# A gate stage whose first pair is multiplied without operand sums, and whose last two pairs are interleaved

## The chip, the cores and the metric

The kernel runs on one NeuronCore of a Trainium2 chip. The metric is the device time of one execution in microseconds (us). TensorE (PE) multiplies, VectorE (DVE) and ScalarE (ACT) prepare operands and take results, GpSimd (POOL) and SyncE (SP) mostly issue DMAs. Each engine works through its own list of instructions; semaphores join the lists.

## The reference

Two residual branches over 2048 tokens of 1024 features, in float32:

```python
# 1: gated MLP, rank-16 adapters chosen by sequence; H = 1024, F = 2752
lora = lambda base, v, A, B: base + 0.5 * einsum(B[idx], einsum(A[idx], v))
act  = silu(lora(x @ W_gate.T, x, A_gate, B_gate)) * lora(x @ W_up.T, x, A_up, B_up)
x    = x + lora(act @ W_down.T, act, A_down, B_down)
# 2: linear layer plus the top 2 of 8 rank-16 experts, by routed gates
gates = top-2 softmax of (x @ Wr.T + 5 * one_hot(language))
x     = x + x @ W.T + 2 * einsum(x @ A.T, gates, B)
```

## The kernel before

The tokens are done in two halves of 1024, each half as two chunks of 512 columns. A half passes three stages: GATE (22 pairs of 128-row tiles of the stacked gate and up weights; pair 0 is the tail of the features and the rank projection), DOWN (12 pairs, in three groups over the depth: 4, 4 and 3 pairs of tiles of `act`) and OUT (5 pairs; pair 0 holds experts and router).

**A pair is seven products.** A pair is a 2x2 block product (two halves of the depth by two chunks or tiles), and it is done by the Strassen-Winograd scheme: seven block products, numbered 1, 2, 5, 6, 7, 4, 3, in place of eight. Products 1, 2, 7 and 4 take a block of weights as it is; 5, 6, 7 and 3 need sums of weight blocks (`weight_sum`, four a pair, the one of 7 written over the block), and 5, 6, 7 and 4 need sums of x blocks (`x_sum`), made once for each half and stage. The operand of product j on the x side is called region j.

**A product is twelve matmuls.** Float32 is carried as a rounded part (hi) and a rest (lo): three passes (hi hi, lo hi, hi lo) over four slices of the depth, each matmul 128x512 (nine in DOWN's third group). ACT rounds the weights of each product (`round_w`), DVE subtracts to get the rest (`split_w`), four steps ahead of PE: after product n, both engines' `ahead` prepares step n+4 in a ring of four (`WRING`). The x regions are rounded and split once a stage (`round_x`, `split_x`; for DOWN `round_v`, `split_v`, by `V_STEPS`). Raw weight tiles land in four slots of `stage`, loaded by SP once `slot_free` allows it; a pair takes two slots.

**Results.** The products of a pair meet in the PSUM banks a to d and `ex`. ACT copies bank a aside (`keep`), DVE adds the parts together (`take_v`, `take_c`, `take_b`, `take_d`, `act0`, `act1`). The adapters enter as short matmuls behind the products, ("L", pair, quarter): in GATE, L(0,*) has no matmul and only marks where pair 0's results are taken, L(1,11) is the first adapter term of pair 1, and so on; they need `ranks` (masked on ACT by `mask_ranks`, rounded by `round_ranks`, split on DVE by `split_ranks`) and the adapter weights `lbw` (`round_lb`, `split_lb`). `make_t` sums the tiles of `act` to the variants that DOWN reads; they go through DRAM (`act_dram`) and are read back by SP's `load_v`.

**Order.** Nothing is scheduled at run time: `schedule(stage)` and `down_schedule()` write out the order of the products, and every engine's code walks that list, doing its part of an entry before it goes to the next. In before, GATE starts with pairs 0 and 1 (products 1 and 2 of both, then 5, 6, 7 in turn), then runs pair by pair, and its last pair is done alone, 5, 6, 3, 7, 4. DOWN starts with two pairs at a time (a duo); its adapter projection L(0,0) (`ldown_part`, 32 matmuls into `ex` that read the regions 1, 5, 2 and 3 and the adapter that `split_ad` writes into `ranks`) stands behind products (0,6) and (1,6).

Of the kernel before, what the change touches and what calls it, by code (L numbers as in the profile page):

```python
# [9 lines left out]
KH = KT // 2  # L10
# [39 lines left out]
def schedule(stage):  # L50


    def products(*of):
        return [("P", p, j) for p, j in of]
# [19 lines left out]
    for p in range(3, last):  # L74
# [9 lines left out]
def down_schedule():  # L84
# [3 lines left out]
    for g in range(len(GROUPS)):  # L88
        for duo in range(2):
# [14 lines left out]
            if g == 0 and duo == 0:  # L104
                at += head(1, 2) + both(5, 6) + [("L", g, 0)] + both(7, 4, 3)
# [36 lines left out]
assert all(len(order) == 4 * n for order, n in zip(SUM_ORDER, PAIRS))  # L142
# [47 lines left out]
V_STEPS = ({1: (-7, -6), 2: (-5, -4), 5: (-1, 0), 6: (1, 2), 3: (3, 4), 7: (5, 6), 4: (7, 8)},  # L190
# [29 lines left out]
PREPARE = ({(0, 2): 6, (1, 2): 7, (1, 5): 4, (1, 6): 3}, {}, {(1, 1): 6, (1, 5): 7, (1, 2): 4, (1, 6): 3})  # L220
V_PIECES = ({1: 0, 2: 4, 5: 8, 6: 10, 7: 12, 4: 14, 3: 16}, {}, {1: 0, 5: 4, 2: 6, 6: 10, 7: 12, 4: 14, 3: 16})
VS = 18
# [3 lines left out]
REGION = {1: 0, 2: 1, 5: 2, 6: 3, 7: 4, 4: 5, 3: 6}  # L226
ROUTE_STEPS = 11
# [25 lines left out]
def sum_no(half, stage, p, j):  # L253
    return 4 * (sum(PAIRS) * half + sum(PAIRS[:stage])) + SUM_ORDER[stage].index((p, j)) + 1


def pair_split(half, stage, p):

    return max(step_no(half, stage, p, j) for j in range(1, 8)) + 1
# [5 lines left out]

def v_before(half, stage):
    return VS * (2 * half + (stage == OUT))

# [25 lines left out]
def cond_resid_kernel(nc, x_t, w_gu, w_down, a_gu, b_gu, a_down, b_down, w_out, a_exp, b_exp, w_route,  # L294
                      adapter_of, language_of, identity, seq_scale, expert_no, out):
    with ExitStack() as ctx:
# [136 lines left out]
        def bank_b(p):  # L433
            return ex[:, 0, :] if p == 1 else bc[:, 0, :]
# [22 lines left out]
        t_made = sem("t_made")  # L457
        v_in = {j: sem(f"v_in{j}") for j in REGION}
# [66 lines left out]
        def output_complete(eng, half, st, p, which):  # L525

            if p >= FIRST_LORA[st]:
# [13 lines left out]
        def slot_free(eng, half, tile):  # L541
# [6 lines left out]
            eng.wait_ge(w_ready, pair_split(of, st, (t - (0, T_DOWN, T_OUT)[st]) // 2))  # L548
# [3 lines left out]
        def _(pool):  # L552
# [55 lines left out]
            for half in range(HALVES):  # L608
                for i in range(FT // 2):
                    for j in (1, 5, 2, 3, 7, 6, 4):  # L610
# [3 lines left out]
                for k, js in ((7, (7, 4)), (5, (5, 6)), (6, (2, 3))):  # L614
# [29 lines left out]
        def _(sp):  # L644
# [65 lines left out]
            for half in range(HALVES):  # L710
# [27 lines left out]
                load_v(half, 0, 7)  # L738
                load_v(half, 0, 4)
# [28 lines left out]
                sp.wait_ge(v_ready, VS * (2 * half + 2))  # L768
# [36 lines left out]
        def _(pe):  # L805
            def x_operand(j, part, k):
                return xv[part][:, REGION[j], k, :]

            def bank_free(half, st, p, j):
# [7 lines left out]
                if j == 1 and (p >= 2 or (st == GATE and half)):  # L817
                    pe.wait_ge(a_read, g - 1 if p != 0 else g)
                elif j == 2 and (p >= 2 or (st == GATE and half)):
                    pe.wait_ge(c_read, g - 1 if p != 0 else g)  # L820
                elif j == 5 and p == 1:
                    if st == GATE and half:
                        pe.wait_ge(expert_read, 2 * half)
                elif j == 5 and g:
# [35 lines left out]
            def ldown_part(half, g):  # L860
# [6 lines left out]
                else:  # L867
                    pe.wait_ge(tail_sum, CHUNKS * (half + 1))
# [22 lines left out]
            def product(half, st, p, j):  # L891
# [15 lines left out]
            def rank_term(half, p, which):  # L907
# [6 lines left out]
                if which == 22:  # L914
                    pe.wait_ge(v_read, pair_no(half, GATE, p) + 1)
# [4 lines left out]
            def expert_term(half, q, which):  # L920
# [3 lines left out]
                if which == 22:  # L924
                    pe.wait_ge(v_read, pair_no(half, OUT, q) + 1)
# [77 lines left out]
        def _(sc):  # L1003
# [3 lines left out]
            def round_w(half, st, p, j):  # L1007
# [5 lines left out]
                if j in (1, 2, 4):  # L1013
                    tile_arrived(sc, half, f2 if j == 4 and st != DOWN else f1)
# [856 lines left out]
```

## Time and profile before

| | |
|---|---|
| median of 3 runs (lowest to highest) | 1652.44 us (1651.47 to 1652.53) |
| the profiled execution's own time | 1655.33 us |
| span of its profile | 1653.7 us |
| PE busy | 1596.6 us, 97%, 6904 matmuls |
| DVE busy | 1167.4 us, 71% |
| ACT busy | 666.5 us, 40% |
| mean granted TensorE clock | 0.987 of full speed |

The span is the time between the first and the last instruction of one profiled execution; the busy times are shares of it. The share of PE counts a matmul as busy until its modelled end, so a stall is better seen as time between the starts of matmuls. A row of the timeline gives the start, the duration, the instruction, and in square brackets how long the engine stood idle before it and what released it.

### The profile page before, as it was taken

How to read it: one execution, taken by the hardware profiler on the slowest of the kernel's cores; microseconds unless marked ns; L12 is line 12 of the kernel's file. 1: busy time of each engine (PE TensorE's matmuls, PEld its weight loads, DVE VectorE, ACT ScalarE, POOL GpSimd, SP SyncE). 2: the span in 40 equal slices, each digit the busy share in tenths (PEclk: the TensorE clock that was granted, in tenths of full speed). 3: DMA queues.
4: the chain of work that ended last, by engine and by line, in shares of the span. 5: the costliest groups of instructions: out<-in, count | busy, mean ns of one | idle time of the engine just before them, and what ended most of it. 6: DMA issues, size and time to landing. Idle time of an engine off the chain costs nothing.

```text
span 1653.7 us, 19727 instructions
## 1 busy us (share of the span) xinstructions
PE 1596.6 (97%) x6904; PEld 1305.4 (79%) x6904; DVE 1167.4 (71%) x1810; ACT 666.5 (40%) x1094; POOL 143.9 (9%) x234
## 2 busy tenths in 40 slices
PE   6999999999999999989999999999999999999999
PEld 5788888888877888777877888888888778877777
DVE  7776666666695868787596666666667869687864
ACT  5543333333452424344355433333334425243532
POOL 4011000010001000000200001101100100000011
PEclk9999999999999999999999999999999999999999
DMA  5235333333454534223723343333335544433154
GB/s 195 69 118 217 114 106 105 106 105 112 156 202 154 202 89 153 90 90 134 157 64 104 106 168 106 110 113 107 110 112 189 186 164 151 128 113 119 65 139 73
DMA packets 99780, 210.99 MB, mean 128 GB/s; under 512 B 9794, under 2 KB 42818, under 8 KB 99682
## 3 DMA queue, kind: packets, MB, share of 16 engines
q1 hardware_dynamic: 79104, 147.48, 27.0%
q0 software_dynamic: 20576, 62.25, 11.9%
q8 instruction: 56, 0.92, 0.2%
q14 instruction: 42, 0.34, 0.1%
q10 hardware_dynamic: 2, 0.00, 0.0%
HBM read 152.54 MB, written 60.03 MB: 129 GB/s over the span
## 4 chain that ended last, share of the span: by engine, by line
PE 80%; DVE 12%; issue 3%; ACT 2%; DMA 2%; SPq 1%; DVEq 0%; ACTq 0%
PE chain L903 32%; PE cd L903 12%; PE bc L903 11%; PE chain L855 11%; PE bc L855 4%; PE cd L855 4%; DVE xv_lo L1326 3%; PE ex L873 3%; DVE wv_lo L1326 2%; DVE xr L1332 2%; DVE xr L1329 1%; DMA stage<-w_down 1%; PE bc L917 1%; DVE xb L1329 1%; PE cd L917 1%
## 5 line engine op out<-in xcount | busy, mean ns | idle before, releaser
L903 PE MATMUL chain<-xv_hi,wv_hi 128*128 128x512 f32 x864 | 342.8, 397 | 26.6 <-ACT xb L1005 13.5
L1326 DVE TENSOR_TENSOR wv_lo<-stage,wv_hi 128x512 fp32r<-128x512 f32 (+1 forms) x312 | 210.0, 675 | 224.1 <-ACT wv_hi L1005 223.8
L903 PE MATMUL chain<-xv_lo,wv_hi 128*128 128x512 f32 x864 | 340.7, 394 | 0.0
L903 PE MATMUL chain<-xv_hi,wv_lo 128*128 128x512 f32 x864 | 340.1, 394 | 0.0
L1005 ACT ACTIVATE wv_hi<-stage 128x512 fp32r<-128x512 f32 (+1 forms) x312 | 192.4, 618 | 346.6 <-PE cd L903 98.5
L1326 DVE TENSOR_TENSOR wv_lo<-sums,wv_hi 128x512 fp32r<-128x512 f32 (+1 forms) x234 | 158.3, 676 | 137.6 <-ACT wv_hi L1005 137.5
L1005 ACT ACTIVATE wv_hi<-sums 128x512 fp32r<-128x512 f32 (+1 forms) x234 | 144.1, 618 | 251.4 <-PE chain L855 105.2
L903 PEld LDWEIGHTS chain<-xv_hi,wv_hi 128*128 128x128 f32 x864 | 164.6, 191 | 66.8 <-ACT xb L1005 17.5
L1005 ACT ACTIVATE xb<-chain 128x512 f32<-128x512 f32 x171 | 101.7, 595 | 243.1 <-PE chain L903 141.2
L903 PEld LDWEIGHTS chain<-xv_hi,wv_lo 128*128 128x128 f32 x864 | 164.6, 190 | 35.1
L903 PEld LDWEIGHTS chain<-xv_lo,wv_hi 128*128 128x128 f32 x864 | 164.7, 191 | 34.0
L855 PE MATMUL chain<-xv_hi,wv_hi 128*128 128x512 f32 x352 | 140.0, 398 | 12.7 <-DVE xr L1329 7.2
L855 PE MATMUL chain<-xv_hi,wv_lo 128*128 128x512 f32 x352 | 139.1, 395 | 0.0
L855 PE MATMUL chain<-xv_lo,wv_hi 128*128 128x512 f32 x352 | 139.0, 395 | 0.0
L903 PE MATMUL cd<-xv_hi,wv_hi 128*128 128x512 f32 x320 | 125.2, 391 | 1.1 <-DVE xr L1329 1.1
L903 PE MATMUL cd<-xv_lo,wv_hi 128*128 128x512 f32 x320 | 124.8, 390 | 0.0
L903 PE MATMUL cd<-xv_hi,wv_lo 128*128 128x512 f32 x320 | 124.7, 390 | 0.0
L903 PE MATMUL bc<-xv_hi,wv_hi 128*128 128x512 f32 x312 | 122.2, 392 | 0.0
L903 PE MATMUL bc<-xv_lo,wv_hi 128*128 128x512 f32 x312 | 121.8, 390 | 0.0
L903 PE MATMUL bc<-xv_hi,wv_lo 128*128 128x512 f32 x312 | 121.6, 390 | 0.0
L1329 DVE TENSOR_TENSOR xr<-xr,chain 128x512 f32<-128x512 f32 x96 | 65.5, 682 | 39.5 <-PE chain L855 39.0
L1326 DVE TENSOR_TENSOR xv_lo<-xv_lo,xv_hi 128x1024 fp32r<-128x1024 f32 (+1 forms) x70 | 92.6, 1323 | 0.0
(150 smaller groups left out, 2470.4 us busy)
## 6 DMA issues: line engine op xcount, KB each, us to landing
stage<-w_gu SPq DMA_DIRECT2D x86, 512.0 KB, 4.5
xv_lo<-act_dram SPq DMA_DIRECT2D x28, 1024.0 KB, 8.0
act_dram<-xr POOLq DMA_DIRECT2D x92, 256.0 KB, 2.3
stage<-w_down SPq DMA_DIRECT2D x16, 1024.0 KB, 6.6
act_dram<-xb POOLq DMA_DIRECT2D x62, 256.0 KB, 2.3
xv_lo<-act_dram SPq DMA_DIRECT2D x14, 768.0 KB, 4.5
xb<-lb_dram SPq DMA_DIRECT2D x132, 64.0 KB, 4.3
xr<-x_t SPq DMA_DIRECT2D x32, 256.0 KB, 6.7
```

What stands on the lines that cost most here:

```text
L855: mm = nc.tensor.matmul(bank_of(DOWN, p, j), wv[w][:, n % WRING, k * P:(k + 1) * P], x_operand(j, a, k), start=opens and k == 0 and (w, a) ...
L873: mm = nc.tensor.matmul(ex[:, 0, :], ad_tile(k, j), x_operand(j, a, k), start=(j, k, a) == (1, 0, HI), stop=(j, k, a) == (3, steps - 1, LO))
L903: mm = nc.tensor.matmul(out_bank, wv[w][:, n % WRING, k * P:(k + 1) * P], x_operand(j, a, k), start=opens and first, stop=last, skip_group ...
L917: nc.tensor.matmul(bank, lbw[0:96, f * 2 * P + c * P:f * 2 * P + (c + 1) * P], ranks[0:96, 2 * c + f, :], start=False, stop=True, skip_gro ...
L1005: return nc.scalar.activation(dst, src, ACT.Copy, **kw)
L1326: return nc.vector.tensor_tensor(dst, whole, high.bitcast(F32), ALU.subtract)
L1329: return nc.vector.tensor_tensor(dst, one, other, ALU.add)
L1332: return nc.vector.tensor_tensor(dst, one, other, ALU.subtract)
```

## The change

1. **GATE's pair 0** is multiplied by eight plain products, numbered 8 to 15, with no operand sums: a block of weights by a block of x each (regions 1, 2, 0 and 3; region 0 is the plain x block that region 7 is later made of, and it stands in region 7's place until then). Their results are copied out by DVE (`take_plain`).
2. **GATE's pairs 1 and 2** are done side by side behind it, so that the regions 5, 6, 7 and 4 are first read by (1,5), (1,6), (1,7) and (1,4). The ranks are masked, rounded and split later in the list: at (2,6), (1,7) and (2,7).
3. **GATE's last two pairs**, 20 and 21, are interleaved. Pair 21's bank b becomes `ex`. One block of pair 20 is copied aside by ACT (`b12_kept`); the last `act1` and `make_t` of pair 20 move to DOWN's steps 1 to 3, those of pair 21 to steps 12 and 13.
4. **DOWN**: L(0,0) moves behind all fourteen products of the first duo; the reads of the x regions on SP and the splits (`V_STEPS`) are earlier by one to three steps; rounding and splitting the adapters of DOWN move to steps 9 and 10.
5. **Tile slots** come free when a pair's last weight sum is made and its last raw block is split, no longer after the split of product 3.
6. **DOWN's end and OUT**: the splits of OUT's region 1 go one to a step (17 to 20), the sums and splits of region 5 to steps 21 to 27, and two of region 2's four splits from DOWN's step 27 to OUT's (1,1). `split_h` goes ahead of `take_v(2)`. The sums and the split of GATE's region 5 for the next half leave OUT's end.

The core of the diff:

```diff
     if stage == GATE:
-        at = products((0, 1), (0, 2), (1, 1), (1, 2), (0, 5), (1, 5), (0, 6), (1, 6), (0, 7)) + terms(0, 11, 22)
-        at += products((1, 7), (0, 4)) + terms(0, 21)
-        at += products((1, 4), (0, 3)) + terms(0, 12) + products((2, 1), (1, 3), (2, 2), (2, 5), (2, 6))
-        at += terms(1, 11, 22, 21, 12) + products((2, 7), (3, 1)) + [("TAIL", 2, 0)] + products((2, 4), (3, 2))
-        at += terms(2, 11, 22, 21) + products((2, 3)) + terms(2, 12)
+        at = products((0, 8), (0, 9), (1, 1), (1, 2), (0, 10), (0, 11), (0, 12)) + terms(0, 21)
+        at += products((0, 13), (0, 14), (0, 15), (2, 1)) + terms(0, 22)
+        at += products((2, 2), (1, 5), (2, 5), (1, 6), (2, 6)) + terms(0, 11, 12) + products((1, 7), (2, 7), (1, 4), (2, 4))
+        at += terms(1, 11, 22, 21)
+        at += products((1, 3)) + terms(1, 12) + products((3, 1)) + [("TAIL", 2, 0)] + products((2, 3))
+        at += terms(2, 11, 22, 21, 12) + products((3, 2))
...
+    if stage == GATE:
+        p, q = last - 1, last
+        at += products((p, 5), (q, 1), (p, 6), (q, 2), (q, 5), (p, 7)) + terms(p, 11, 22) + products((q, 6), (p, 4))
+        at += terms(p, 21) + products((q, 7), (p, 3)) + terms(p, 12) + products((q, 4)) + terms(q, 11, 22, 21)
+        return at + products((q, 3)) + terms(q, 12)
...
             if g == 0 and duo == 0:
-                at += head(1, 2) + both(5, 6) + [("L", g, 0)] + both(7, 4, 3)
+                at += head(1, 2) + both(5, 6, 7, 4, 3) + [("L", g, 0)]
...
-V_STEPS = ({1: (-7, -6), 2: (-5, -4), 5: (-1, 0), 6: (1, 2), 3: (3, 4), 7: (5, 6), 4: (7, 8)},
+V_STEPS = ({1: (-8, -7), 2: (-6, -5), 5: (-4, -3), 6: (-1, 0), 7: (1, 2), 4: (4, 5), 3: (7, 8)},
...
-PREPARE = ({(0, 2): 6, (1, 2): 7, (1, 5): 4, (1, 6): 3}, {}, {(1, 1): 6, (1, 5): 7, (1, 2): 4, (1, 6): 3})
+PREPARE = ({(1, 1): 0, (1, 2): 3, (0, 12): 5, (0, 14): 6, (2, 1): 7, (1, 5): 4}, {}, {(1, 1): 6, (1, 5): 7, (1, 2): 4, (1, 6): 3})
...
 def pair_split(half, stage, p):
 
-    return max(step_no(half, stage, p, j) for j in range(1, 8)) + 1
+    return max(step_no(half, stage, p, j) for j in (1, 2, 5, 6, 7, 4, *PLAIN) if (p, j) in STEP[stage]) + 1
...
-            eng.wait_ge(w_ready, pair_split(of, st, (t - (0, T_DOWN, T_OUT)[st]) // 2))
+            p = (t - (0, T_DOWN, T_OUT)[st]) // 2
+            eng.wait_ge(w_ready, pair_split(of, st, p))
+            if (st, p) != (GATE, 0):
+                eng.wait_ge(sum_ready, sum_no(of, st, p, 3))
...
-                        if (p, j) == (0, 1):
-                            split_x(half, OUT, 2, 2)
-                            split_x(half, OUT, 2, 3)
+                        if (p, j) in ((0, 1), (1, 1)):
+                            split_x(half, OUT, 2, 2 * p)
+                            split_x(half, OUT, 2, 2 * p + 1)
```

The first place is DVE's list at GATE's start, where `wv_lo<-stage` is the split of a raw weight block (or `wv_lo<-sums` that of a weight sum), `sums<-` a weight sum, `xr<-xr` an x sum and `xv_lo<-xr` an x split. Before, behind the splits of the first four steps:

```order
L1329 TENSOR_TENSOR sums<-stage 128x512 [waits rank_ready]
L1332 TENSOR_TENSOR xr<-xr 128x2x512 [waits x_in1_1,x_in1_0,v_ready,x_in0_1,x_in0_0]
L1326 TENSOR_TENSOR wv_lo<-sums,wv_hi 128x512 [waits w_hi]
L1332 TENSOR_TENSOR xr<-xr 128x2x512 [waits x_in1_3,x_in1_2,v_ready,x_in0_3,x_in0_2]
L1326 TENSOR_TENSOR xv_lo<-xr,xv_hi 128x1024 [waits v_hi] x2
L1329 TENSOR_TENSOR sums<-stage 128x512 [waits stage_in3]
L1332 TENSOR_TENSOR sums<-sums,stage 128x512 [waits sum_ready,stage_in0]
```

And now, where the third split of the row `x3` is that of (2,1), step 10, the first to read a tile of pair 2:

```order
L1375 TENSOR_TENSOR wv_lo<-stage,wv_hi 128x512 [waits w_hi] x3
L1378 TENSOR_TENSOR sums<-stage 128x512 [waits stage_in3]
L1381 TENSOR_TENSOR xr<-xr 128x2x512 [waits x_in1_1,x_in1_0,v_ready,x_in0_1,x_in0_0]
L1381 TENSOR_TENSOR xr<-xr 128x2x512 [waits x_in1_3,x_in1_2,v_ready,x_in0_3,x_in0_2]
L1375 TENSOR_TENSOR xv_lo<-xr,xv_hi 128x1024 [waits v_hi] x2
L1375 TENSOR_TENSOR wv_lo<-stage,wv_hi 128x512 [waits w_hi]
L1378 TENSOR_TENSOR sums<-stage 128x512 [waits stage_in1]
L1375 TENSOR_TENSOR wv_lo<-sums,wv_hi 128x512 [waits w_hi]
L1381 TENSOR_TENSOR sums<-sums,stage 128x512 [waits sum_ready,stage_in2]
L1381 TENSOR_TENSOR xr<-xr 128x2x512 [waits v_ready,t_ready,x_in1_5,x_in1_4]
L1381 TENSOR_TENSOR xr<-xr 128x2x512 [waits v_ready,t_ready,x_in1_7,x_in1_6]
```

The x sums of region 5, and all weight sums, now stand behind the split of (2,1); before, they stood behind the splits of pair 0's and pair 1's raw blocks.

The second place is DVE's list early in DOWN, where `xr<-xr,chain` takes a product's result out of a bank, `xv_lo<-xv_lo` splits a region of DOWN and `ranks<-xb,ranks` splits the adapter for L(0,0). Before:

```order
L1326 TENSOR_TENSOR wv_lo<-stage,wv_hi 128x512 [waits w_hi]
L1332 TENSOR_TENSOR sums<-stage,sums 128x512 [waits stage_in0]
L1326 TENSOR_TENSOR xv_lo<-xv_lo,xv_hi 128x1024 [waits down_v_hi]
L1726 MEMSET xb 128x512
L1326 TENSOR_TENSOR ranks<-xb,ranks 128x4x32 [waits ad_hi]
L1326 TENSOR_TENSOR ranks<-xb,ranks 128x4x32 x4
L1329 TENSOR_TENSOR xr<-xr,chain 128x512 [waits acc_in2,product_done]
L1326 TENSOR_TENSOR wv_lo<-stage,wv_hi 128x512 [waits w_hi]
L1332 TENSOR_TENSOR sums<-stage,sums 128x512 [waits stage_in2]
L1326 TENSOR_TENSOR xv_lo<-xv_lo,xv_hi 128x1024 [waits down_v_hi]
```

And now, behind the last split of a region of that group:

```order
L1375 TENSOR_TENSOR xv_lo<-xv_lo,xv_hi 128x1024 [waits down_v_hi]
L1805 MEMSET ranks 128x4x64
L1806 MEMSET ranks 128x4x128
L1807 MEMSET xb 128x512
L1378 TENSOR_TENSOR xr<-xr,chain 128x512 [waits acc_in1,product_done]
L1375 TENSOR_TENSOR wv_lo<-stage,wv_hi 128x512 [waits w_hi]
L1375 TENSOR_TENSOR ranks<-xb,ranks 128x4x32 [waits ad_hi]
L1375 TENSOR_TENSOR ranks<-xb,ranks 128x4x32 x4
L1378 TENSOR_TENSOR xr<-xr,chain 128x512 [waits acc_in3,product_done]
```

The splits of the regions 7 and 4 came behind the adapter's splits before; now all of the group's regions are split ahead of them.

## Rows read from the trace of the kernel before

**Rows 1.** The page's first line: the span.
```profile
span 1653.7 us, 19727 instructions
```
**Rows 2.** Busy time by stretch: length, busy of PE, PEld, DVE, ACT, POOL; clock; DMA.
```profile
94.00:432.00 338.00, 338.00 (x1485) 278.89 (x1484) 219.12 (x341) 128.68 (x223) 35.69 (x65) 1.00 0.35 122
22.38:91.33 68.95, 60.49 (x241) 47.77 (x240) 55.59 (x74) 35.68 (x58) 16.05 (x14) 0.93 0.27 85
...
432.24:524.55 92.31, 85.55 (x353) 68.79 (x352) 67.25 (x100) 36.76 (x57) 8.57 (x16) 0.94 0.55 193
...
834.00:907.00 73.00, 68.20 (x289) 55.04 (x289) 58.73 (x78) 39.11 (x65) 3.01 (x5) 0.98 0.27 73
```
**Rows 3.** PE's waits, grouped: for whom, us in total, times, longest us.
```profile
PE chain L903 <- ACT xb L1005: 13.5, 5, 4.1
```
**Rows 4.** Timeline of PE at GATE's start, half 0.
```profile
31.18 0.47 PE L903 MATMUL chain<-xv_hi,wv_hi 128*128 128x512 f32 x1 [2.82 <-DVE wv_lo L1326]
...
32.24 0.63 PE L903 MATMUL chain<-xv_hi,wv_hi 128*128 128x512 f32 x1
32.67 0.63 PE L903 MATMUL chain<-xv_lo,wv_hi 128*128 128x512 f32 x1
...
42.61 0.79 PE L903 MATMUL chain<-xv_hi,wv_hi 128*128 128x512 f32 x1 [4.10 <-ACT xb L1005]
```
**Rows 5.** Timeline of DVE: x sum, x split, two weight splits, split of the ranks.
```profile
25.77 2.35 DVE L1332 TENSOR_TENSOR xr<-xr 128x1024 f32<-128x1024 f32 x2
28.11 2.36 DVE L1326 TENSOR_TENSOR xv_lo<-xr,xv_hi 128x1024 fp32r<-128x1024 f32 x2
...
67.85 0.68 DVE L1492 CAST ranks<-xr 32x1024 fp32r<-32x1024 f32 x1
...
71.73 0.69 DVE L1326 TENSOR_TENSOR wv_lo<-stage,wv_hi 128x512 fp32r<-128x512 f32 x1
...
739.59 1.28 DVE L1326 TENSOR_TENSOR wv_lo<-stage,wv_hi 128x512 fp32r<-128x512 f32 x2
```
**Rows 6.** Timeline of SP's queue and of ACT at GATE's start, half 0.
```profile
28.69 1.27 SPq L677 DMA_DIRECT2D xb<-lb_dram  x3
50.00 0.83 SPq L651 DMA_DIRECT2D stage<-w_gu  x2
...
53.67 0.63 ACT L1005 ACTIVATE wv_hi<-stage 128x512 fp32r<-128x512 f32 x1 [1.89 <-DMA stage<-w_gu]
...
59.88 3.66 ACT L1005 ACTIVATE xr<-xb,scale_of 32x256 f32<-32x256 f32 x8
...
64.58 1.99 ACT L1005 ACTIVATE ranks<-xr 32x1024 fp32r<-32x1024 f32 x2
```
**Rows 7.** Timeline of PE at DOWN's start, half 0.
```profile
493.67 0.79 PE L873 MATMUL ex<-xv_hi,ranks 128*128 128x512 f32 x1 [4.04 <-DVE ranks L1326]
...
511.93 0.47 PE L855 MATMUL chain<-xv_hi,wv_hi 128*128 128x512 f32 x1 [2.67 <-DVE xv_lo L1326]
```
**Rows 8.** Timeline of SP's queue, DVE and PE in DOWN's third group, half 0.
```profile
673.77 2.47 SPq L697 DMA_DIRECT2D stage<-w_down  x2
...
678.22 0.56 DVE L1329 TENSOR_TENSOR sums<-stage 128x384 f32<-128x384 f32 x1 [2.42 <-DMA stage<-w_down]
...
679.43 0.50 PE L855 MATMUL chain<-xv_hi,wv_hi 128*128 128x512 f32 x1 [1.58 <-DVE xr L1329]
...
709.96 0.50 PE L855 MATMUL chain<-xv_hi,wv_hi 128*128 128x512 f32 x1 [1.71 <-DVE xr L1329]
```
**Rows 9.** Timeline of PE in OUT: (0,7) in both halves, the experts' first terms.
```profile
744.77 0.64 PE L903 MATMUL chain<-xv_hi,wv_hi 128*128 128x512 f32 x1 [3.06 <-ACT xb L1005]
...
779.46 0.70 PE L968 MATMUL ex<-ranks,lbw 128*128 128x512 f32 x2 [1.14 <-issue]
...
1562.24 0.50 PE L903 MATMUL chain<-xv_hi,wv_hi 128*128 128x512 f32 x1 [3.06 <-ACT xb L1005]
1562.58 0.40 PE L903 MATMUL chain<-xv_lo,wv_hi 128*128 128x512 f32 x1
```

More of the change, by code:

```diff
@@ L141 @@
 SUMS, SUM_ORDER = zip(*(sum_schedule(list(s)) for s in STEP))
-assert all(len(order) == 4 * n for order, n in zip(SUM_ORDER, PAIRS))
+assert all(len(order) == 4 * n for order, n in zip(SUM_ORDER, (PAIRS[GATE] - 1, *PAIRS[DOWN:])))
+PLAIN = {8: (0, 0), 9: (0, 1), 10: (1, 0), 11: (1, 1), 12: (0, 0), 13: (0, 1), 14: (1, 0), 15: (1, 1)}
+BLOCK = {1: (0, 0), 2: (0, 1), 4: (1, 1), 7: (1, 0), **PLAIN}
 CHAIN_PAIRS = PAIRS[GATE] + PAIRS[OUT]
@@ L253, in sum_no, with kept_no @@
 def sum_no(half, stage, p, j):
-    return 4 * (sum(PAIRS) * half + sum(PAIRS[:stage])) + SUM_ORDER[stage].index((p, j)) + 1
+    before = [len(order) for order in SUM_ORDER]
+    return sum(before) * half + sum(before[:stage]) + SUM_ORDER[stage].index((p, j)) + 1
 def pair_split(half, stage, p):
-    return max(step_no(half, stage, p, j) for j in range(1, 8)) + 1
+    return max(step_no(half, stage, p, j) for j in (1, 2, 5, 6, 7, 4, *PLAIN) if (p, j) in STEP[stage]) + 1
 def pair_no(half, stage, p):
     return CHAIN_PAIRS * half + (PAIRS[GATE] if stage == OUT else 0) + p
+def kept_no(half, stage, p):
+    return pair_no(half, stage, p) - half - 1
 def v_before(half, stage):
-    return VS * (2 * half + (stage == OUT))
+    return sum(VS) * half + sum(VS[:stage])
 def t_before(half, stage):
@@ L525, in output_complete @@
         def output_complete(eng, half, st, p, which):
-            if p >= FIRST_LORA[st]:
+            if st == GATE and p == 0:
+                eng.wait_ge(product_done, produced(half, st, p, {11: 9, 21: 11, 12: 13, 22: 15}[which]))
+            elif p >= FIRST_LORA[st]:
                 eng.wait_ge(lora_done, lora_no(half, st, p, which))
@@ L823, in bank_free @@
                         pe.wait_ge(expert_read, 2 * half)
+                elif j == 5 and p == PAIRS[GATE] - 1:
+                    pe.wait_ge(tail_sum, CHUNKS * (half + 1))
                 elif j == 5 and g:
@@ L867, in ldown_part @@
                 else:
-                    pe.wait_ge(tail_sum, CHUNKS * (half + 1))
+                    pe.wait_ge(b_read, pair_no(half, GATE, PAIRS[GATE] - 1) + 1)
                 steps = GROUPS[g][1]
@@ L934, in tail_terms @@
                 pe.wait_ge(b_read, pair_no(half, GATE, 1) + 1)
+                pe.wait_ge(c_read, pair_no(half, GATE, 0) + 1)
                 for c in range(CHUNKS):
@@ L1012, in round_w @@
                     sc.wait_ge(product_done, n - WRING + 1)
-                if j in (1, 2, 4):
-                    tile_arrived(sc, half, f2 if j == 4 and st != DOWN else f1)
-                    src = w_block(half, st, p, j == 4, j != 1)
+                if j in (1, 2, 4, *PLAIN):
+                    row, col = BLOCK[j]
+                    tile_arrived(sc, half, f2 if row and st != DOWN else f1)
+                    src = w_block(half, st, p, row, col)
                 else:
@@ L1045, in region_free @@
             def region_free(half, st, j, i):
-                if st == GATE and half:
-                    sc.wait_ge(product_done, produced(half - 1, OUT, PAIRS[OUT] - 1, j))
+                if st == GATE and j == 7:
+                    sc.wait_ge(product_done, produced(half, GATE, 0, 14))
+                elif st == GATE and half:
+                    sc.wait_ge(product_done, produced(half - 1, OUT, PAIRS[OUT] - 1, j or 7))
                 elif st == OUT and i == 0:
@@ L1279, in _ @@
                         ahead(half, BEFORE[OUT] + STEP[OUT][(p, j)])
+                        if (p, j) == (0, 1):
+                            round_x(half, OUT, 2, 2)
+                            round_x(half, OUT, 2, 3)
                         if (p, j) in PREPARE[OUT]:
@@ L1293, in _ @@
                                 round_w(half + 1, GATE, *first[1])
-                                round_xs(half + 1, GATE, 5)
                             if j == 4:
@@ L1412, in x_sum @@
                 elif j == 7:
+                    if st == GATE:
+                        dve.wait_ge(v_ready, before + V_PIECES[st][0] + i + 1)
                     less(block_of(0, 1), block_of(1, 1), block_of(0, 1)).then_inc(t_ready, 1)
@@ L1472, in take_d, with take_plain @@
                 output_complete(dve, half, st, p, 12)
-                dve.wait_ge(v_read, g + 1)
+                dve.wait_ge(v_read, kept_no(half, st, p) + 1)
                 add(x01 if dst is None else dst, x01, bank_d).then_inc(d_read, 1)
+            def take_plain(half, which):
+                bank, dst, done = {11: (ex[:, 1, :], xr[:, 6, 0:CH], c_read), 12: (bank_d, xr[:, 6, CH:NT], d_read),
+                                   22: (bank_b(0), buf(0, 1, 1), b_read)}[which]
+                output_complete(dve, half, GATE, 0, which)
+                if which != 22:
+                    dve.wait_ge(v_ready, v_before(half, GATE) + VS[GATE])
+                if which == 22 and half:
+                    dve.wait_ge(out_stored[0][1][1], out_stores(half - 1, 4))
+                nc.vector.tensor_copy(dst, bank).then_inc(done, 1)
             def act0(half, p):
@@ L1700, in _ @@
                             tail_product(half)
-                        elif j == 5 and p >= 3:
+                        elif j == 5 and 3 <= p < PAIRS[GATE] - 1:
                             split_lb(half, p)
@@ L1756, in _ @@
                     if kind == "P":
+                        if (p, j) == (2, 6):
+                            split_h(half)
                         if j == 6:
@@ L1766, in _ @@
                             split_expert(half, 1)
-                        if (p, j) == (2, 6):
-                            split_h(half)
                         if j == 5 and p >= 3:
@@ L1775, in _ @@
                                 split_xs(half + 1, GATE, 2)
-                                x_sums(half + 1, GATE, 5)
                                 split_step(half + 1, GATE, 0)
@@ L1781, in _ @@
                                 split_w(half + 1, GATE, *first[2])
-                                split_xs(half + 1, GATE, 5)
                     elif kind == "LOGITS":
```

219 lines of the change are left out of this document (126 added, 93 removed).

## The prediction

> **What bounds the kernel now.** I read the page first: the profiled execution spans 1653.7 us [rows 1], and PE is busy nearly all of it. Then busy time by stretch, because a mean hides where PE stands. Between 94 and 432 us PE never waits: 338.00 us hold 1485 matmuls, so a matmul costs 0.2276 us and a product of twelve 2.73 us [rows 2]. That is the yardstick: a stretch loses what its length exceeds its matmuls (one less than the row counts, since each window ends on the start of one) by 0.2276. GATE's start in half 0, from (0,5) to (3,5), has 240 and loses 14.3 us; the same in half 1, from (0,1) on, 288 in 73.0 and loses 7.5; the joint of GATE and DOWN, from (20,5) to the end of DOWN's first duo, 352 in 92.31 and loses 12.2 [rows 2], in half 1 as well. So PE bounds the steady part, which the change leaves alone, and the joints hold what can be won.
>
> The chain of waits and the timeline name the losses. PE waits five times, 13.5 us in all, for ACT's copy of bank a [rows 3]. At GATE's start it stands 2.82 us for the weight split of (0,6) and 4.10 for that copy before (0,7). Behind such a stall matmuls start 0.43 us apart (32.24, 32.67) in place of 0.23, at 1.2 GHz in place of 2.4 [rows 4]. I count what that adds product by product: 1.1 to 1.7 us behind a stall of about 3, 2.4 to 2.8 behind one of 4, about 0.1 behind a short one. At the joint PE waits 4.04 us for L(0,0)'s adapter and 2.67 for a split of region 4 [rows 7]; with 2.7 and 1.5 of slow matmuls, and about 1 of small waits, these are the 12.2.
>
> **GATE's start: +2.3 us in half 0, +8.1 in half 1.** The sums of pair 0 go (four weight sums, and what waited for them), and one product comes, 2.73 us a half. Then the walk through the queues. Tile slots are four and pairs 0 and 1 hold them all, so pair 2's first tile is loaded once the split of (0,15), step 9, is done, for which the ring of four wants product 5 finished. In half 0 product 4 starts where (0,5) did, 22.4; product 5 ends at 27.8, rounding and splitting put (0,15)'s rest at 29.0, and SP is with `load_lb` until 30.0. A tile takes 3.67 us from issue to ACT's round of it (50.00 to 53.67) [rows 6]; with the round the split of (2,1) starts at about T0 = 34.6. In half 1 the same count from its start gives T0 = start + 22.1.
>
> Behind that split DVE's list holds every weight sum and x sum of the new start, so DVE stands about 6 us ahead of T0 and is then busy without a gap. With 1.18 us for an x sum or an x split of 1024 (two are 2.35 and 2.36), 0.60 for anything of 512 [rows 5], the weights of (2,5) are ready at T0+13.6, of (2,6) at T0+21.4, ACT's copy for (1,7) at T0+27.1 (behind the rounding of region 4). PE, which reaches (2,1) late, at 38.8, would want them at about T0+12.3, T0+19.1 and T0+24.2: stalls of 1.3, 2.3 and 2.9 us. Then the ranks: ACT masks them for 3.66 us and rounds them for 1.99 [rows 6], DVE splits them for 3.9 (67.85 to 71.73) [rows 5], all now behind (2,6) and (1,7), so the adapter weights of L(1,11) are split at T0+42.8, 3.3 us after PE is there. The two long stalls slow 3.1 us more, two small ones are 1.0. (3,5) starts at T0+59.0: 93.6 where it was 91.33, and start + 81.1 where it was 73.0 [rows 2]. In half 0 the old stalls pay for most of it, in half 1 there was less to win.
>
> The row that this rests on is of another place: a weight sum at 678.22 waits 2.42 us for a tile's DMA, and the evictions behind it on DVE wait too, until PE stands 1.58 us for one at 679.43 [rows 8]. The Trainium skill, "TensorE: Matmul & The Clock Gate", section "Architectural detail: the array is 16× 32×32, not 1× 128×128", says that VectorE and ScalarE are strict FIFOs, which speaks against putting all sums behind one wait. By that rule the start costs what I worked out; if sums could pass the waiting split, they would fill the idle 6 us, and the start would be as in rival 1.
>
> **GATE to DOWN: -10.2 us in each half.** The stall at L(0,0) goes because L(0,0) stands behind fourteen products: 74.7 us after (20,5), while its adapter's split, now at steps 9 and 10, is done at 70.4. The one for region 4 goes since its splits are three steps earlier. What hides their work is DVE, which I find busy from 22 to 67 us after (20,5) without a gap; if it runs late, both stalls come back. Next late are the adapter weights of pair 21 (split at 32.1, wanted at 30.9: 1.2 us) and the evictions ahead of (0,7) and (1,7), 0.5 and 0.3. That is 2.0 in place of 12.2. The copy of `b12` costs ACT 0.5 us and lands 0.2 us ahead of its reader; later than that, it costs what it is late.
>
> **DOWN's end: -3.9 us in each half.** The tile that the sum at 678.22 waits for is issued at 673.77, behind the split of (8,3). The sum of (8,3) ends some 4 us earlier, and now frees the slot: the stall at (9,4) goes, 1.58 us and 0.3 of slow matmuls. The one at (10,4), 1.71 and 0.3, goes because six or so of DVE's 0.6 us pieces stand elsewhere [rows 8].
>
> **OUT: +1.9 and +3.4 us, and -1.4 in each half.** Two splits of 0.60 come ahead of the x sums of region 6 in a DVE chain without gaps, so ACT's copy before (0,7) is 1.2 us later: 3.06 becomes 4.3. A stall of 4 slows 2.4 us: in half 0 1.7 of it was there, in half 1 nearly nothing (1562.24 to 1562.58 is 0.34). The wait at the experts' first terms, 1.14 [rows 9] and its shadow, goes with `split_h` ahead of `take_v(2)`: 1.4.
>
> **The sum**: 2.3 + 8.1 - 20.4 - 7.8 + 5.3 - 2.8 = -15.3 us. The profiled execution's own time is 1655.33, its span and 1.6 around it; that becomes 1640.0. The median of the runs is 2.9 lower, so I predict **1637** for it.
>
> **Bounds.** The start's cost has no row with this order. From below: no stall at all there. Then (3,5) comes 252 matmuls behind 22.38, at 79.7, and 300 behind half 1's start, at 68.3: -11.6 and -4.7. From above: each of the four stalls of the start is one of 4.1 with its 2.4, 26 us a half in place of 14.1: +12 a half more. I stay by the walk, since it uses rows for every piece, and PE's waits at this place before are of the same sizes (2.8, 4.1).
>
> **Rivals.**
> 1. *The start's stalls don't come.* For it: DVE idles ahead of T0, so a tile that lands sooner moves all of it; against it, the slots. Sum: -16.3 - 20.4 - 7.8 + 5.3 - 2.8 = -42.0, 1610. Half of the stalls gives 1624.
> 2. *The joint keeps its stalls, slower than before.* One mechanism: DVE, 67 us busy of 92 [rows 2], gets the same work and pair 20's `make_t` into the stretch where the splits of DOWN's regions must end, and the adapter's split, at 70.4, is late for L(0,0). With 10.2 back in each half the sum is +5.1: 1657.5. It decides from 7.7 a half; the adapter's split would have to be 4.3 us late before it costs anything. The region reads against it: they are issued earlier.
> 3. *Half of it*: one of the two halves of the joint, or OUT's stall growing by another product: 1647.
> 4. *The slots don't come free earlier*, because SP stands at another wait ahead of that load: DOWN's end keeps 3.9 a half, 1645.
>
> **How the numbers follow.** The forecast with its own range of 1630 to 1643 has 0.5; rival 1, half or whole, 0.2; rivals 3 and 4 0.18; rival 2 0.12. A measurement of this kernel can tell about 0.2%, 3.3 us, from no change. Rival 2 ends slower where most of its price comes, 0.09, and within 0.2% where the joint gives back some 8 us a half and not 10, 0.04 with what is left of it; the rest is faster, 0.87. The range reaches to half of rival 1 and past rival 3, and leaves out the whole of rival 1 and rival 2: 1622 to 1648.
>
> **What the changed profile would show.** (1) SP's issue of pair 2's first tile near 30 and DVE idle ahead of (2,1)'s split: if the idle is there and PE stalls at (2,6), (1,7) and L(1,11), the walk is right; if (3,5) starts before 88 in half 0, it is wrong. (2) PE without a wait at L(0,0) and (0,4); a wait there is rival 2. (3) No wait at (9,4); the tile's issue at about 670 on the old scale. (4) A longer wait at (0,7) in OUT. I would be wrong most of all if the x sums were not what the start waits for, or if the pair of GATE pairs at the end waits for a bank that the order of the list doesn't show.

## The result, and the profile after

The median of 20 runs is 1649.88 us (1647.96 to 1651.35) against 1652.55 us of the kernel before (20 runs, 1651.03 to 1654.78). The ratio of the runs is 0.9981, with a 95% interval of 0.9974 to 0.9988. By the medians the changed kernel is 2.7 us faster, where 15.3 were forecast, and its time lies outside the range of 1622 to 1648. The profiled execution took 1649.75 us, close to its median; that of before lay 2.8 above its own, so the spans differ by more (5.6) than the medians.

The page's first line, after, for [rows 1]:

```profile
span 1648.1 us, 19967 instructions
```

PE's waits, grouped, after, for [rows 3] (for whom, us in total, times, longest):

```profile
PE bc L937 <- DVE xb L1548: 14.8, 2, 7.4
PE cd L951 <- DVE lbw L1375: 10.1, 4, 4.1
PE chain L937 <- ACT xb L1040: 8.5, 2, 4.3
...
PE chain L888 <- DVE xr L1378: 1.5, 6, 0.3
```

The first row is new, and is the largest: twice, once a half, PE stands 7.4 us for DVE's line 1548. That is `take_plain`, the plain copy of a bank. The second is the wait for split adapter weights: L(1,11) twice, 4.1 us each, and L(21,11) twice, 0.9 each. The third is (0,7) in OUT; the copies of bank a at GATE's start are gone from it. The last is PE's wait until DVE has taken DOWN's results out of a bank, 7.2 us in the kernel before.

Busy time by stretch, after, for [rows 2] (columns as there): GATE's start of half 0 from the same fifth product to (3,5), the joint of half 0 with 397 matmuls from (20,5) on, and GATE's start of half 1:

```profile
22.36:98.86 76.50, 63.76 (x253) 50.52 (x252) 58.02 (x74) 36.14 (x55) 8.45 (x13) 0.91 0.22 73
...
439.75:532.00 92.25, 91.06 (x398) 74.15 (x397) 74.30 (x112) 40.84 (x67) 9.01 (x17) 1.00 0.56 193
828.67:915.08 86.41, 73.61 (x302) 58.78 (x301) 61.23 (x78) 42.15 (x66) 2.15 (x4) 0.92 0.21 60
```

In 92.25 us, about the length in which 352 matmuls ran before, 397 run now: 397 times 0.2276 is 90.36, so 1.9 us are lost where 12.2 were. The starts lose 76.5 - 252 x 0.2276 = 19.1 and 86.41 - 300 x 0.2276 = 18.1, where they lost 14.3 and 7.5. (The row of half 1 counts 302: 300, the start of (3,5), and the end of OUT's last adapter matmul.) By the starts of PE's products, the whole span comes apart so; half 1 of the kernel before is counted from 834.00, where OUT's last matmul ends, as its (0,1) waits 0.7 us there:

| stretch | before | after | change | forecast |
|---|---|---|---|---|
| half 0: start of the span to GATE (3,5) | 91.33 | 98.86 | +7.5 | +2.3 |
| half 0: GATE (20,5) to DOWN (8,1) | 214.37 | 204.30 | -10.1 | -10.2 |
| half 0: DOWN (8,1) to OUT (0,1) | 73.16 | 69.79 | -3.4 | -3.9 |
| half 0: OUT | 114.22 | 114.83 | +0.6 | +0.5 |
| half 1: start to GATE (3,5) | 73.01 | 86.41 | +13.4 | +8.1 |
| half 1: GATE (20,5) to DOWN (8,1) | 214.69 | 204.32 | -10.4 | -10.2 |
| half 1: DOWN (8,1) to OUT (0,1) | 74.63 | 69.79 | -4.8 | -3.9 |
| half 1: OUT to the end | 116.47 | 118.03 | +1.6 | +2.0 |

The steady part between (3,5) and (20,5), 340.9 us in each half, is the same in both kernels. Six of eight stretches came within 1 us of the forecast. Both starts missed, each by 5.2 or 5.3 us. The timeline of DVE and then of PE, after, at GATE's start in half 0, for [rows 4, 5]:

```profile
28.66 0.69 DVE L1375 TENSOR_TENSOR wv_lo<-stage,wv_hi 128x512 fp32r<-128x512 f32 x1 [0.89 <-ACT wv_hi L1040]
33.65 0.69 DVE L1375 TENSOR_TENSOR wv_lo<-stage,wv_hi 128x512 fp32r<-128x512 f32 x1 [4.29 <-ACT wv_hi L1040]
...
46.53 0.69 DVE L1375 TENSOR_TENSOR wv_lo<-sums,wv_hi 128x512 fp32r<-128x512 f32 x1
...
48.93 2.35 DVE L1381 TENSOR_TENSOR xr<-xr 128x1024 f32<-128x1024 f32 x2
51.34 2.36 DVE L1375 TENSOR_TENSOR xv_lo<-xr,xv_hi 128x1024 fp32r<-128x1024 f32 x2
53.61 0.68 DVE L1548 COPY xb<-bc 128x512 f32<-128x512 f32 x1
```

```profile
54.35 0.80 PE L937 MATMUL bc<-xv_hi,wv_hi 128*128 128x512 f32 x1 [7.36 <-DVE xb L1548]
...
80.49 0.80 PE L951 MATMUL cd<-ranks,lbw 96*128 96x512 f32 x1 [4.14 <-DVE lbw L1375]
```

The split of (2,1) is at 33.65: that is the prediction's T0, a microsecond ahead of its walk through the queues. DVE is idle for 4.29 us ahead of it, where the walk had about 6. From there DVE runs without a gap, and the split of (2,5)'s weights begins at 46.53 and takes 0.69, so they are ready at T0+13.6, as walked. But (2,5) does not start then. It writes bank b, `bc`, in which pair 0's last quarter still stands, and the copy that empties it comes at 53.61, behind the x sums (48.93) and splits (51.34) of region 7. The second stall, L(1,11), is where the walk had one, 4.14 us in place of 3.3.

### The profile page after: what moved, and what is told of

The parts are those of the page before. It is cut to its first block and busy times, and to the rows that moved or that the text cites. A ratio compares the mean times of both kernels' runs of the same rounds, so it can differ in the third digit from the quotient of the medians.

```text
span 1648.1 us, 19967 instructions
## 1 busy us (share of the span) xinstructions
PE 1596.7 (97%) x6928; PEld 1307.6 (79%) x6928; DVE 1169.5 (71%) x1806; ACT 669.8 (41%) x1096; POOL 137.4 (8%) x234
## 3 DMA queue, kind: packets, MB, share of 16 engines
q0 software_dynamic: 20576, 62.25, 12.2%
## 5 line engine op out<-in xcount | busy, mean ns | idle before, releaser
L1375 DVE TENSOR_TENSOR wv_lo<-stage,wv_hi 128x512 fp32r<-128x512 f32 (+1 forms) x320 | 216.3, 677 | 220.2 <-ACT wv_hi L1040 219.5
L937 PE MATMUL chain<-xv_hi,wv_hi 128*128 128x512 f32 x848 | 333.7, 393 | 8.6 <-ACT xb L1040 8.5
L1040 ACT ACTIVATE wv_hi<-stage 128x512 fp32r<-128x512 f32 (+1 forms) x320 | 197.6, 619 | 340.8 <-PE cd L937 95.2
L937 PE MATMUL chain<-xv_lo,wv_hi 128*128 128x512 f32 x848 | 332.1, 392 | 0.0
L937 PE MATMUL chain<-xv_hi,wv_lo 128*128 128x512 f32 x848 | 331.8, 391 | 0.0
L937 PEld LDWEIGHTS chain<-xv_lo,wv_hi 128*128 128x128 f32 x848 | 160.4, 189 | 33.4
L888 PE MATMUL chain<-xv_hi,wv_hi 128*128 128x512 f32 x352 | 138.3, 393 | 1.5 <-DVE xr L1378 1.5
L888 PE MATMUL chain<-xv_lo,wv_hi 128*128 128x512 f32 x352 | 137.2, 390 | 0.0
L888 PE MATMUL chain<-xv_hi,wv_lo 128*128 128x512 f32 x352 | 137.1, 390 | 0.0
L937 PE MATMUL cd<-xv_hi,wv_hi 128*128 128x512 f32 x328 | 129.8, 396 | 0.0
L937 PE MATMUL cd<-xv_lo,wv_hi 128*128 128x512 f32 x328 | 129.5, 395 | 0.0
L937 PE MATMUL cd<-xv_hi,wv_lo 128*128 128x512 f32 x328 | 129.2, 394 | 0.0
L602 POOL DMA_DIRECT2D act_dram<-xb x62 | 33.8, 545 | 659.7 <-DVE xb L1384 633.8
```

Of the source, the lines that this page charges most:

```text
L602: pool.dma_start(act_dram[half, i, REGION[j]], variant(j, i)).then_inc(stored[j], 16)
L888: mm = nc.tensor.matmul(bank_of(DOWN, p, j), wv[w][:, n % WRING, k * P:(k + 1) * P], x_operand(j, a, k), start=opens and k == 0 and (w, a) ...
L937: mm = nc.tensor.matmul(out_bank, wv[w][:, n % WRING, k * P:(k + 1) * P], x_operand(j, a, k), start=opens and first, stop=last, skip_group ...
L1040: return nc.scalar.activation(dst, src, ACT.Copy, **kw)
L1375: return nc.vector.tensor_tensor(dst, whole, high.bitcast(F32), ALU.subtract)
```

## The experiments

Eight kernels ran, in two sets of four (e1 to e4, e5 to e8); each ratio is against runs of the kernel before on the chip of its set.

### The copy, one product earlier

```diff
-        at += products((0, 13), (0, 14), (0, 15), (2, 1)) + terms(0, 22)
-        at += products((2, 2), (1, 5), (2, 5), (1, 6), (2, 6)) + ...
+        at += products((0, 13), (0, 14), (0, 15)) + terms(0, 22)
+        at += products((2, 1), (2, 2), (1, 5), (2, 5), (1, 6), (2, 6)) + ...
```

> The changed kernel, with the place where pair 0's quarter 22 is taken (the copy of bank b by VectorE) one product earlier in the order: behind (0,15), ahead of (2,1). The computation is the same. Theory 'the copy': (2,5) writes the bank that the copy empties, and the copy stood behind the sums and splits of region 7; it should come at about 47.7 us instead of 53.61, (2,5) should wait about 1.5 us instead of 7.5, then (2,6), (1,7) and L(1,11) wait 2 to 3 us each as in the prediction, (3,5) at about 93 instead of 98.9, in both halves, and the time falls by about 11 us against the changed kernel, to about 1639. Rival 'the amount of work on VectorE': the sums and splits behind the wait for pair 2's tile are what holds PE, whichever instruction it meets first; PE waits as long later, (3,5) stays within 1.5 us of 98.9, and the time stays at 1650.

e1: 1640.38 us (5 runs), ratio 0.9926 [0.9912, 0.9939]. The timeline of DVE and of PE in this run, half 0:

```profile
47.90 0.68 DVE L1548 COPY xb<-bc 128x512 f32<-128x512 f32 x1
...
52.10 2.36 DVE L1375 TENSOR_TENSOR xv_lo<-xr,xv_hi 128x1024 fp32r<-128x1024 f32 x2
```

```profile
48.63 0.79 PE L937 MATMUL bc<-xv_hi,wv_hi 128*128 128x512 f32 x1 [2.50 <-DVE xb L1548]
...
60.68 0.50 PE L937 MATMUL chain<-xv_hi,wv_hi 128*128 128x512 f32 x1 [2.26 <-ACT xb L1040]
...
76.44 0.50 PE L951 MATMUL cd<-ranks,lbw 96*128 96x512 f32 x1 [2.95 <-DVE lbw L1375]
```

Nothing but the place of one 0.68 us copy was changed, and (2,5) starts 5.7 us earlier; it still waits for the copy, 2.50 us in half 0 and 1.60 in half 1. (3,5) starts at 92.06 in half 0 and 82.2 us after the start of half 1, against 98.86 and 86.41, and against 93.6 and 81.1 in the prediction. The stalls that the walk had named, (1,7) and L(1,11), are there now; that of (2,6) is not in half 0 and is 0.85 us in half 1. The theory of the copy holds: with the same work on VectorE, the two starts are 11.0 us shorter together, and the time is some 9 us less, where about 11 were expected. The amount of work on VectorE alone is not what cost the difference.

### The sums of region 5 ahead of the waiting split

```diff
-PREPARE = ({(1, 1): 0, (1, 2): 3, (0, 12): 5, (0, 14): 6, (2, 1): 7, (1, 5): 4}, ...
+PREPARE = ({(1, 1): 0, (1, 2): 3, (0, 11): 5, (0, 14): 6, (2, 1): 7, (1, 5): 4}, ...
```

> As the run before it, and the x sums and splits of region 5 one entry earlier, so that they stand ahead of the split of (2,1) on VectorE, where it stood idle for 4.3 us. The computation is the same. Theory 'the wait for pair 2's tile with the sums behind it': the idle time is filled with 4.7 us of work, all that stands behind comes some 4.4 us earlier, (3,5) at about 88.5 in half 0, and the time is about 9 us below that of the run before it, some 1630. Rival 'ScalarE or the adapters': L(1,11) stays where ScalarE's masking of the ranks puts it, (3,5) comes as in the run before it within 1 us, and the time too.

e2: 1632.48 us (4 runs), ratio 0.9872 [0.9857, 0.9887], 7.9 below the run before it, where 9 were expected. The timeline of DVE and of PE, half 0:

```profile
27.57 2.36 DVE L1381 TENSOR_TENSOR xr<-xr 128x1024 f32<-128x1024 f32 x2
29.92 2.37 DVE L1375 TENSOR_TENSOR xv_lo<-xr,xv_hi 128x1024 fp32r<-128x1024 f32 x2
34.12 0.69 DVE L1375 TENSOR_TENSOR wv_lo<-stage,wv_hi 128x512 fp32r<-128x512 f32 x1 [1.83 <-ACT wv_hi L1040]
...
43.57 0.68 DVE L1548 COPY xb<-bc 128x512 f32<-128x512 f32 x1
```

```profile
72.23 0.50 PE L951 MATMUL cd<-ranks,lbw 96*128 96x512 f32 x1 [3.32 <-DVE lbw L1375]
```

The sums fill most of the idle time (1.83 us of it are left), the copy comes 4.3 us earlier than in the run before, (2,5) no longer waits, and L(1,11) comes 4.2 us earlier: the ranks' masking on ScalarE moves with PE and does not hold L(1,11) at a fixed time. Less of this reaches (3,5) than was expected: it starts at 89.63, where 88.5 was expected, and 79.3 us after the start of half 1, which is 2.4 and 3.0 us earlier than in the run before. In half 1, L(1,11) waits longer (4.17 us, 2.97 in the run before). So what stands behind the wait for pair 2's tile did set the start, as the prediction had it, and DVE's list can be written so that this costs less.

### The old start with all the rest

The start of `schedule`, its waits and its sums as in the kernel before; all else as in the changed one:

```diff
-        at = products((0, 8), (0, 9), (1, 1), (1, 2), (0, 10), (0, 11), (0, 12)) + terms(0, 21)
...
+        at = products((0, 1), (0, 2), (1, 1), (1, 2), (0, 5), (1, 5), (0, 6), (1, 6), (0, 7)) + terms(0, 11, 22)
...
-PREPARE = ({(1, 1): 0, (1, 2): 3, (0, 12): 5, (0, 14): 6, (2, 1): 7, (1, 5): 4}, ...
+PREPARE = ({(0, 2): 6, (1, 2): 7, (1, 5): 4, (1, 6): 3}, ...
```

> The changed kernel with the GATE start of the kernel before (pair 0 by seven products with sums, the sums of region 5 at OUT's end) and all the rest of the change. The computation is the same. Theory 'two parts that cancel': the change's starts cost 7.5 us in half 0 and 13.4 in half 1 and all the rest gains 23.6, so without the starts the time is about 1629. Rival 'the gain at the joints hangs on the new start' (as by the sums that left OUT's end): the time is 1640 or more.

e3: 1625.98 us (5 runs), ratio 0.9836 [0.9822, 0.9849], where about 1629 was expected. The span's row, the same view as above:

```profile
span 1624.1 us, 19934 instructions
```

(3,5) starts at 89.68, and 72.1 us after the first product of half 1 (72.2 in the kernel before, counted in the same way); the joints take 204.37 and 204.31, as in the changed kernel. So the gain at the joints does not hang on the new start: the rest is worth 1.6% by itself, and the new start gives nearly all of it back. With both corrections of the runs above, the new start is still 6.5 us dearer than the old one. Its one more product in each half, 2 x 2.73 us, is about as much.

### The slots of the weight tiles, freed late

```diff
-    return max(step_no(half, stage, p, j) for j in (1, 2, 5, 6, 7, 4, *PLAIN) if (p, j) in STEP[stage]) + 1
+    return max(step_no(half, stage, p, j) for j in (1, 2, 5, 6, 7, 4, 3, *PLAIN) if (p, j) in STEP[stage]) + 1
```

> The changed kernel with tile slots freed as before, behind the split of product 3 too. The computation is the same. Theory 'the slot': the tile of pair 10 is issued some 4 us later, the wait before (9,4) of 1.7 us returns in both halves, in the third group of DOWN alone, and the time rises by about 4 us. Rival 'VectorE's lighter list': the wait before (9,4) went because splits were spread out, it does not return, and the time is that of the changed kernel.

e4: 1659.99 us (5 runs), ratio 1.0041 [1.0027, 1.0054]. PE and SP's queue in DOWN's third group, half 0, in this run, and then SP's queue of the changed kernel:

```profile
678.58 0.50 PE L888 MATMUL chain<-xv_hi,wv_hi 128*128 128x512 f32 x1 [1.90 <-DVE xr L1378]
...
672.66 2.51 SPq L723 DMA_DIRECT2D stage<-w_down  x2
```

```profile
667.26 3.72 SPq L723 DMA_DIRECT2D stage<-w_down  x2
```

In the changed kernel the tile is issued at 667.26, and (9,4) has no wait; with the slot freed late it is issued at 672.66, and (9,4) waits 1.90 us. (8,1) stands 1.35 us later there, so 4.05 us of the 5.40 are the slot's. The stretch from (8,1) to OUT takes 71.98 instead of 69.79, in both halves alike, so the theory of the slot holds for (9,4). "In the third group alone" was wrong: at GATE's start pair 3's tiles are late too (issued at 71.87 instead of 64.96 in half 0), L(1,11) waits 6.42 and 6.28 us instead of 4.14 and 4.15, and (3,5) comes 1.4 us later in half 0 and 2.7 later after the start of half 1. That makes most of the rest of the 10 us.

### L(0,0) behind fourteen products, alone

The kernel before, with:

```diff
-                at += head(1, 2) + both(5, 6) + [("L", g, 0)] + both(7, 4, 3)
+                at += head(1, 2) + both(5, 6, 7, 4, 3) + [("L", g, 0)]
```

> The kernel before with one part of the change alone: L(0,0) behind all fourteen products of DOWN's first duo. The computation is the same. Theory 'the place of L(0,0)': its wait of 4.2 us with 2.7 of slow matmuls goes in each half, the wait at (0,4) stays at about 2.8, and the time falls by some 14 us, to about 1639. Rival 'VectorE's splits stand behind it': the splits of regions 7 and 4 come on VectorE behind the adapter's splits, so PE arrives 6.9 us earlier and waits 6.9 us longer for them, at (0,7) or (0,4); the time stays within 3 us of 1653.

e5: 1659.56 us (10 runs), ratio 1.0028 [1.0019, 1.0038]: slower. DVE and PE at DOWN's start, half 0:

```profile
492.35 1.03 DVE L1326 TENSOR_TENSOR ranks<-xb,ranks 128x128 fp32r<-128x128 f32 x5
...
495.09 1.22 DVE L1326 TENSOR_TENSOR xv_lo<-xv_lo,xv_hi 128x1024 fp32r<-128x1024 f32 x1
```

```profile
496.46 0.77 PE L855 MATMUL chain<-xv_hi,wv_hi 128*128 128x512 f32 x1 [7.10 <-DVE xv_lo L1326]
```

PE passes the old place of L(0,0) and stands 7.10 us before (0,7) for region 7's split, which is at 495.09 on DVE, behind the adapter's. That is the rival's mechanism; the wait at (0,4) stays too, 2.67 us. The rival had the time within 3 us of 1653, and it came out above that: in the profiled execution (1665.23 us) the stretch from (20,5) to (8,1) takes 216.24 and 216.91 us, where the kernel before has 214.37 and 214.69. The forecast named two reasons for this step, the place of L(0,0) and the earlier splits. The place alone does not pay. In the changed kernel, which has both, neither (0,7) nor (0,4) waits for a split; a kernel with the earlier splits alone was not run.

### Two splits of OUT's region 2, back in DOWN

Run e3 with:

```diff
                         if at in (25, 27):
                             split_x(half, OUT, 5, at // 2 - 12)
+                        if at == 27:
+                            split_x(half, OUT, 2, 0)
+                            split_x(half, OUT, 2, 1)
...
-                        if (p, j) in ((0, 1), (1, 1)):
-                            split_x(half, OUT, 2, 2 * p)
-                            split_x(half, OUT, 2, 2 * p + 1)
+                        if (p, j) == (0, 1):
+                            split_x(half, OUT, 2, 2)
+                            split_x(half, OUT, 2, 3)
```

> Run e3 with the two splits of OUT's region 2 on VectorE back at step 27 of DOWN's last group. The computation is the same. Theory 'two splits in a chain without gaps': the wait before (0,7) in OUT falls from 4.43 to about 3.2 us with 0 to 1.7 of slow matmuls instead of 1.7, in both halves, no wait comes in DOWN's third group, and the time falls by 2.5 to 5 us. Rival 'they only move the load': the splits delay evictions, a wait before (10,4) or (11,4) of 1 us or more comes, and the time stays within 1 us of that of e3.

e6: 1622.64 us (5 runs), ratio 0.9811 [0.9798, 0.9825], the fastest here; e3 had 0.9836 in its set, so this is 0.25% or 4 us below it, though the ends of the two intervals touch. PE before (0,7) in OUT, in the changed kernel, for [rows 9], and in this run:

```profile
740.06 0.80 PE L937 MATMUL chain<-xv_hi,wv_hi 128*128 128x512 f32 x1 [4.27 <-ACT xb L1040]
```

```profile
729.08 0.50 PE L931 MATMUL chain<-xv_hi,wv_hi 128*128 128x512 f32 x1 [3.07 <-ACT xb L1034]
```

The wait falls by 1.20 us, two pieces of 0.60 (e3 has 4.26 here), in both halves, and no new wait comes in DOWN's third group. The two waits make 2.4 of the 4 us. The twelve matmuls behind them lost 0.12 and 1.63 us to slowness in this run, and 1.70 and 1.71 in e3; that makes 1.7 more.

### split_h where it was, and all of OUT's preparation where it was

Two more kernels from e3. The first:

```diff
-                        if (p, j) == (2, 6):
-                            split_h(half)
                         if j == 6:
                             take_v(half, OUT, p)
...
+                        if (p, j) == (2, 6):
+                            split_h(half)
```

> Run e3 with split_h behind the other work of OUT's (2,6), as before. The computation is the same. Theory: the experts' first terms wait 1.3 us again in each half and the time rises by about 2.8 us. Rival: the longer wait at (0,7) has moved PE back against VectorE, no wait comes, and the time is that of e3.

e7: 1628.88 us (4 runs), ratio 0.9848 [0.9833, 0.9863], 0.12% or 2 us above e3's, about what two such waits cost; the intervals overlap, so it is the row that decides. The wait is there in both halves, and e3 has none at this place:

```profile
765.82 0.47 PE L997 MATMUL ex<-ranks,lbw 128*128 128x512 f32 x1 [1.15 <-issue]
```

The second puts the rounding, the sums and the splitting of OUT's regions back; a part of its edit on VectorE is:

```diff
-                        if at in (17, 18, 19, 20):
-                            split_x(half, OUT, 1, at - 17)
+                        if at in (17, 18):
+                            split_x(half, OUT, 1, 2 * (at - 17))
+                            split_x(half, OUT, 1, 2 * (at - 17) + 1)
...
-                        if at in (25, 27):
-                            split_x(half, OUT, 5, at // 2 - 12)
+                        if at in (21, 22):
+                            split_x(half, OUT, 5, at - 21)
```

> Run e3 with all rounding and splitting of OUT's x regions where it stood before (two of region 1's splits at a step, region 5 at steps 19 to 22, region 2 at 27 and OUT's (0,1)). The computation is the same. Theory of the prediction: the wait before (10,4) of 1.7 to 1.9 us comes back in both halves, the one before (0,7) falls to about 3.2, and the time lies 0 to 4 us above that of the run with region 2 alone moved back. Rival: (10,4) went because the tile slots come free earlier, no wait comes there, and the time is that of the run with region 2 alone moved back.

e8: 1627.43 us (5 runs), ratio 0.9839 [0.9826, 0.9853], 4.8 above e6, where 0 to 4 were expected. PE before (10,4) in DOWN and (0,7) in OUT:

```profile
696.88 0.50 PE L882 MATMUL chain<-xv_hi,wv_hi 128*128 128x512 f32 x1 [1.71 <-DVE xr L1370]
...
731.69 0.50 PE L931 MATMUL chain<-xv_hi,wv_hi 128*128 128x512 f32 x1 [3.06 <-ACT xb L1034]
```

The wait at (10,4) is back to the hundredth [rows 8], in both halves, while the slots still come free early. So it was the spread of this work that took it away, not the slots; and as e6, with two splits of region 2 moved back, has no wait there, it was that of the regions 1 and 5, by all that these runs show.

## Why the prediction was wrong, point by point

**GATE's start** is the step that failed. The prediction set PE's three products (2,5), (2,6) and (1,7) against their weights and against ACT's copy of bank a, and got stalls of 1.3, 2.3 and 2.9 us. It did not ask which bank (2,5) writes. In the kernel before, PE has no wait at (2,5), so no row pointed to the bank; now its reader is a copy that DVE's list holds behind region 7's sums and splits. So the prediction put the wait for that bank at nothing, without a reason. The stall is one of 7.4 us, with 2.4 us of slow matmuls behind it in half 0 and 1.7 in half 1, in place of the three. It takes in the stalls at (2,6) and (1,7), which are covered behind it, and L(1,11) moves with PE: 4.1 us in place of 3.3. Per half that made 5.2 or 5.3 us more. With the copy one product earlier (e1) the time is 1640.4, 3.4 above the forecast of 1637. The start of half 0 is then 1.5 us shorter than forecast and that of half 1 is 1.1 longer, so the walk's other stalls came out in their sum, and not one by one.

The prediction had the wait for a tile with all sums behind it, and that part held: T0 at 33.65, DVE idle before it (4.3 us in place of 6) and busy after it, weights at T0+13.6; e2 shows what it costs by taking a part of it away. That VectorE works strictly in the order of its list, the Trainium skill's rule in the prediction ("TensorE: Matmul & The Clock Gate", "Architectural detail: the array is 16× 32×32, not 1× 128×128"), agrees with the trace, and reached further than I took it: the copy was ready to run when (0,15) ended at 38.7 and ran 14.9 us later.

**The joint** came as forecast, 10.1 and 10.4 for 10.2, with L(21,11) waiting 0.93 us and (0,7) 0.27. Its reason was given as two that each take away a stall; e5 shows that the first alone loses 0.3%. What the earlier splits alone are worth, or the interleaving of pairs 20 and 21, no run shows.

**DOWN's end** was -3.4 and -4.8 for -3.9, with both causes as named, shown by e4 and e8. It is more in half 1 because there, in the kernel before, the twelve matmuls behind (10,4) lost 1.73 us, and 0.15 in half 0. **OUT** was +0.6 and +1.6 for +0.5 and +2.0, with its causes shown by e6 and e7. That the sizes agree so closely is in part luck: behind the same wait of 4.26 or 4.27 us before (0,7) the slow matmuls lost 2.5 and 2.3 us in the changed kernel, and 1.6 to 2.5 in the runs e1 to e4.

**The numbers.** Rivals 2 to 4 laid the danger at the joint, in OUT's stall and at DOWN's end, and these held. The prediction named a bank that the order doesn't show as a danger for the last two pairs of GATE, and did not look for one at the start. The result lies within 0.2% of no change, for which it had a chance of 0.04, but by a way that no rival held. The bound from above at the start, four stalls of 4.1 us with their slow matmuls, would have held the case (+12 a half more, where +5.2 came), but the range stopped at 1648, because the walk was taken for complete. The 14.1 us of stalls that this bound sets its 26 against are 13.9 in half 0 (93.6 less 79.7) and 12.8 in half 1 (81.1 less 68.3), which changes nothing in this.

## What to carry to other kernels

For each instruction that is moved ahead, list everything that it waits for: operands and also the place it writes to, and find the reader that empties that place in its own engine's list. A copy of 0.68 us is nothing on the engine's busy time, and it held the path for 7.4 us; with 4.7 us of sums and splits moved from in front of it to behind it, that was 2.5. A change of several parts is worth taking apart: here one part gained 1.6% and another gave nearly all of it back.

## What the runs showed of the hardware

What PE loses in slow matmuls behind a stall is not fixed by the stall's length. Before (0,7) in OUT the wait was 3.06 or 3.07 us in eight places of four kernels, and the twelve matmuls behind it lost 1.71 and 0.12 us in the kernel before, 2.56 and 1.66 in e5, 0.12 and 1.63 in e6, 1.29 and 1.60 in e8. In [rows 9] the two starts at 1562.24 and 1562.58 show the cheap case. So an estimate for one such stall can be off by over 1 us either way.
